# First loads in quarters, late weights loaded in pieces, shared scale chains, a product kept in DRAM, and a shorter Gram sum

### What does this kernel compute?

```python
# x: (32, 256, 512) fp32; adj: (256, 256) fp32, sparse with its diagonal
h = relu(layernorm(x));  x = x + L0(h)      # attention over 512 columns, wm = adj
h = relu(layernorm(x));  x = x + L13(h, lang1, grav1, V1, O1)
h = relu(layernorm(x));  x = x + einsum('bnf,nm->bmf', h, adj * adj) + bias
h = relu(layernorm(x));  x = x + L13(h, lang3, grav3, V3, O3)

def L13(h, W_lang, W_grav, W_V, W_O):       # all four W are 512 x 512 fp32
    z_l, z_g, v = h @ W_lang.T, h @ W_grav.T, h @ W_V.T
    zn = z_l / max(norm(z_l), EPS)
    A_l = max(zn @ zn.T, 0) * not_eye
    d2 = max(sq + sq.T - 2 * z_g @ z_g.T, 0)          # sq: row sums of z_g * z_g
    A_g = exp(-d2 / (2 * sigma**2)) * not_eye
    K = w_l * row_stochastic(A_l * adj) + (1 - w_l) * row_stochastic(A_g * adj)
    return K @ v @ W_O.T
```

### What does the change do?

It has five parts beside a new ORDER on every engine.

1. First loads: adj is issued first and on another queue; the transposed adj is no longer loaded but made by four transposes on TensorE; the first halves of V1 and O1 come as quarters; the order of the loads is new. The warm-up is gone.
2. The layer 3 matrices lang3, grav3 and vo3 are loaded twice in pieces of 128 rows (256 KB) through two small tiles, once for the maxima (LX) and once to be split (LS). vo3 is stored to DRAM for this.
3. Scale chains are shared: four sets in place of seven. The late set's maxima are brought together through DRAM.
4. The square of adj is made and split on GpSimd and ScalarE, not on VectorE and ScalarE.
5. In layers 1 and 3 the Gram sum of lang computes one off-diagonal block whole, so one of its four transposes by the unit matrix falls away, and K x V orders its products so that V's low half is waited for last.

```diff
 ORDER = {
     "load": """
-        a0X W0M0 W1M0 W0M1 W1M1 b0X W0B W2M0 W2M1 W3M0 W3M1 W4M0 W4M1 W5M0 W5M1 W6M0 W6M1 W7M0 W7M1 A0X B0X""",
+        W0A W0Q0 W1Q0 a0X b0X W0Q1 W1Q1 W2M0 W2M1 W0M1 W1M1 W3M0 W3M1 W5LX0 W4M0 W4M1 W5M0 W5M1 W5LX1 W5LX2
+        W5LX3 W6LX0 W6LX1 A0X W6LX2 W6LX3 W4VO0 W4VO1 W4LX0 W4LX1 W4LX2 W4LX3 W3BC B0X W0B W5LS0 W5LS1 W5LS2
+        W5LS3 W6LS0 W6LS1 W6LS2 W6LS3 W4LS0 W4LS1 W4LS2 W4LS3""",
...
-        W0WU W0MR W3PF0 W3PF1 W3PF2 W3PR0 W3PR1 W1MR W3PR2 W3PR3 W2MR a0QA a0AH0 a0AH1 W3MR b0QA b0AH0 b0AH1
+        W0MR W0TA W3PF1 W3PF2 W3PF0 W3PS0 W3PS2 W3PS1 a0QA a0AH0 a0AH1 W3PR0 a0QK W3PR1 W3PR2 W1MR W3PR3
...
-        MATS = ["adj", "qk", "lang1", "grav1", "vo1", "lang3", "grav3", "vo3"]
-        SCALE_SETS = [["adj", "qk"]] + [[name] for name in MATS[2:]]
+        MATS = ["adj", "qk", "lang1", "grav1", "vo1", "vo3", "lang3", "grav3"]
+        SCALE_SETS = [["adj", "qk"], ["lang1", "grav1"], ["vo1"], ["vo3", "lang3", "grav3"]]
...
+            def load_late(kind):
+
+                def step(s, j, k, part):
+
+                    name = MATS[k + 1]
+                    n = LATE_LOADS.index(of_matrix(kind, name, part))
+                    if n > 1:
+                        last = LATE_LOADS[n - 2]
+                        m, p = MATS[int(last[1]) + 1], int(last[-1])
+                        if last[2:4] == "LX" and kind == "LS":
+                            sp.wait_ge(scaled, LATE_SET + 1)
+                        elif last[2:4] == "LX":
+                            sp.wait_ge(*max_of(of_matrix("MX", m, p)))
+                        else:
+                            sp.wait_ge(*low_of(m, p))
+                    if name == "vo3":
+                        sp.wait_ge(vo1_quarter_or_vo3_stored, 16 * 4)
+                    sp.dma_start(late_tile[n % 2][:], late_matrices[name][part * P:(part + 1) * P, :]).then_inc(
+                        late_landed[n % 2], 16)
+                return step
...
                     for et in range(DT):
                         pe.matmul(to[:, 0:C], u[s][0][:, et, 0:P], once_and_twice(s, hi, et), start=False,
                                   stop=False, skip_group_check=True)
-                    for nt in range(CT):
+                    for et in range(DT):
+                        pe.matmul(to[:, 0:C], u2[s][:, et, 0:P], u[s][1][:, et, :], start=False, stop=False,
+                                  skip_group_check=True)
+                    if which == "grav":
...
+                    else:
+                        for et in range(DT):
+                            pe.matmul(to[:, P:C], u[s][1][:, et, 0:P], u2[s][:, et, P:C], start=False,
+                                      stop=False, skip_group_check=True)
                         for et in range(DT):
-                            mm = pe.matmul(to[:, nt * C:(nt + 1) * C], u2[s][:, et, nt * P:(nt + 1) * P],
-                                           u[s][1][:, et, :], start=False, stop=False, skip_group_check=True)
+                            mm = pe.matmul(to[:, C + P:2 * C], u2[s][:, et, P:C], u[s][1][:, et, P:C], start=False,
+                                           stop=False, skip_group_check=True)
...
                         for mt in range(CT):
+                            if which == "lang" and (nt, mt) == (0, 1):
+                                continue
...
                 if part == 0:
+                    pe.wait_ge(kth_done[s], kth_done.at(j, li + 1))
+                    pe.wait_ge(vh_done[s], vh_done.at(j, 2 * li + 2))
+                    product(0, 0, 0, start=True)
+                    pe.wait_ge(ktl_done[s], ktl_done.at(j, li + 1))
+                    product(0, 1, 0)
+                    pe.wait_ge(vl_done[s], vl_done.at(j, 2 * li + 1))
+                    product(1, 0, 0, start=True)
+                    product(1, 1, 0)
+                else:
                     pe.wait_ge(vl_done[s], vl_done.at(j, 2 * li + 2))
-                    pe.wait_ge(kth_done[s], kth_done.at(j, li + 1))
-                else:
-                    pe.wait_ge(ktl_done[s], ktl_done.at(j, li + 1))
...
-            def warm_up(s, j, layer, n):
-
-                pe.wait_ge(consts_made, 3)
-                for k in range(34):
-                    pe.transpose(bank[1][2][:, 0:P], ident[:], ident[:])
+            def turn_adj(s, j, k, n):
+
+                pe.wait_ge(pool_made, 3)
+                pe.wait_ge(adj_landed, 16)
+                for ct in range(CT):
+                    for ot in range(CT):
+                        mm = pe.transpose(adjT_ps[:, ct, ot * P:(ot + 1) * P], adj_sb[:, ot, ct * P:(ct + 1) * P],
+                                          ident[:])
+                mm.then_inc(adjT_turned, 1)
...
             def find_max(s, j, k, n):
 
+                name = MATS[k + 1]
+                if parts_of(name) == 4:
+                    b, count = late_load(name, "LX", n)
+                    dve.wait_ge(late_landed[b], count)
+                    data = late_tile[b][:]
...
+            def adj_square(s, j, layer, n):
+
+                pool.wait_ge(scaled, 1)
+                pool.tensor_scalar(adj_scaled, adj_sb[:], s_of("adj"), None, ALU.mult).then_inc(pool_made, 1)
+                pool.wait_ge(pool_made, made_by_pool("W0SQ")[1] - 1)
+                pool.tensor_tensor(adj_squared, adj_scaled, adj_scaled, ALU.mult).then_inc(pool_made, 1)
```

More of the change, by code:

```diff
@@ L265, in once_and_twice @@
             return every[:, begin:begin + 2 * step].rearrange("p (t n) -> p t n", t=2)[:, :, 0:P]
-        diag = both("diag", [P, 2, CT, P])
+        diag = sb("diag", [P, CT, P])
+        late_tile = [sb(f"late_tile_{k}", [P, N]) for k in range(2)]
+        late_rows = sb("late_rows", [P, P * 3])
         dgl = both("dgl", [P, CT])
@@ L368, in build @@
             "o3": [words(E_pair[1][:]).rearrange("p (t n) -> p t n", t=4)[:, 2 * k:2 * k + 2, :] for k in range(2)],
-            "lang3": pieces(words(h_pair[1][:]), words(hT_pair[1][:])),
-            "grav3": pieces(words(zz[1][:, 2:4]), words(zz[1][:, 4:6])),
         }
-        adjT_f = flat(uv[1][:])[:, 0:CT * C].rearrange("p (t c) -> p t c", t=CT)
+        adjT_ps = bank[0][1][:].rearrange("p (t c) -> p t c", t=CT)
         adj_scaled, adj_squared = [flat(xs[1][:])[:, k * CT * C:(k + 1) * CT * C].rearrange("p (t c) -> p t c", t=CT)
                                    for k in range(2)]
[L376 to L379, removed]
+        product = {"vo1": pieces(flat(r12[1][:]), flat(uv[1][:])),
+                   "vo3": pieces(words(h_pair[1][:]), words(hT_pair[1][:]))}
+        late_landed = [one(f"late_landed_{k}") for k in range(2)]
+        w_landed = {"lang1": one("lang1_landed"), "grav1": one("grav1_landed")}
+        abs_max_dram = nc.dram_tensor("late_abs_max", (P * 3,), F32, kind="Internal").ap()
+        vo3_dram = nc.dram_tensor("late_vo3", (N, N), F32, kind="Internal").ap()
+        vo1_quarter_or_vo3_stored = one("vo1_quarter_or_vo3_stored")
+        late_matrices = {"vo3": vo3_dram, "lang3": matrices["lang3"], "grav3": matrices["grav3"]}
         vo_landed = {name: one(f"factors_of_{name}_landed") for name in ("vo1", "vo3")}
-        vo1_half_landed = one("vo1_half_landed")
+        vo1_quarter_landed = one("vo1_quarter_landed")
         c_landed = one("c_landed")
-        v_landed = one("v_landed")
-        consts_made = one("consts_made")
+        adj_landed = one("adj_landed")
+        adjT_turned = one("adjT_turned")
+        pool_made = one("pool_made")
         max_found = one("max_found")
@@ L389, in build @@
         adj_lo = one("adj_lo")
-        squared = one("squared")
         vo_ps = one("vo_ps")
@@ L398, in build, with of_matrix, counted, made_by_pool @@
         biased = signal("biased", CT)
[L400 to L408, removed]
+        def of_matrix(step, name, half):
+            return f"W{MATS.index(name) - 1}{step}{half}"
+        def counted(engine, step, gives):
+            done = ORDER[engine].split()
+            return sum(gives.get(d[0] + d[2:].rstrip("0123456789"), 0) for d in done[:done.index(step) + 1])
+        POOL_GIVES = {"WCO": 5, "WOF": 1, "WSQ": 2, "WSL": 1}
+        def made_by_pool(step):
+            return pool_made, counted("pool", step, POOL_GIVES)
+        def max_of(step):
+            return max_found, counted("dve", step, {"WMX": 1, "WMF": 1})
+        def high_of(name, part):
+            return w_hi, counted("act", of_matrix("HI", name, part), {"WHI": 1})
+        def low_of(name, part):
+            return w_lo, counted("dve", of_matrix("LO", name, part), {"WLO": 1})
+        def parts_of(name):
+            return 4 if name in late_matrices else 2
+        LATE_LOADS = [step for step in ORDER["load"].split() if step[2:4] in ("LX", "LS")]
+        def late_load(name, step, part):
+            n = LATE_LOADS.index(of_matrix(step, name, part))
+            return n % 2, 16 * (n // 2 + 1 + (step == "LS"))
+        max_bank = bank[1][3]
         def product_bank(tile):
```

(77 more changed lines are left out.)

236 lines of the change are left out of this document (121 added, 115 removed).

### Where does the old version spend its time?

The page is one execution under the profiler, slowest core; times in us unless marked ns, Lnnn a source line. Parts: engine busy times, 40 slices in busy tenths (PEclk is TensorE's granted clock), DMA queues, the critical chain, the costliest instruction groups (busy, mean ns, idle before and its releaser), DMA issues.

```text
span 313.1 us, 5345 instructions; the slowest of 8 cores (309.4 to 313.1 us)
## 1 busy us (share of the span) xinstructions
PE 286.0 (91%) x2078; PEld 205.0 (65%) x2078; DVE 230.9 (74%) x630; ACT 161.2 (51%) x282; POOL 35.5 (11%) x58
## 2 busy tenths in 40 slices
PE   7197898899899999899999999999999899889995
PEld 7143654648777777567978757788676567668742
DVE  0267999999999698986869884674739765847483
ACT  1054477699545936578657632436326351463350
POOL 1120000010012002424100000110005101420000
PEclk9879979999999999999999999999999999999999
DMA  6999700020020000000000001100000000000003
GB/s 148 310 264 324 257 7 0 2 68 2 0 70 0 2 0 2 1 2 0 2 1 2 0 1 69 67 2 2 0 0 3 0 3 0 0 2 0 2 0 135
DMA packets 7449, 13.71 MB, mean 44 GB/s; under 512 B 640, under 2 KB 1152, under 8 KB 7424
## 3 DMA queue, kind: packets, MB, share of 16 engines
q1 hardware_dynamic: 5584, 10.75, 11.1%
q10 hardware_dynamic: 1840, 2.63, 2.5%
HBM read 11.28 MB, written 2.10 MB: 43 GB/s over the span
## 4 chain that ended last, share of the span: by engine, by line
PE 52%; DVE 28%; DMA 6%; ACT 5%; issue 3%; POOL 2%; SPq 2%; DVEq 0%; ACTq 0%
PE bank_b L583 12%; PE bank_a L583 9%; DMA hT_a<-lang 6%; PE bank_a L655 6%; PE bank_b L655 5%; PE bank_b L468 4%; DVE part_max L1181 4%; PE bank_a L468 3%; DVE stats_a L956 2%; PE bank_b L611 2%; DVE w_lang_l L1229 2%; DVE w_vo_l L1229 2%; DVE h_a L980 1%; ACT t_ln_a L760 1%; PE bank_b L724 1%
## 5 line engine op out<-in xcount | busy, mean ns | idle before, releaser
L583 PE MATMUL bank_a<-hT_a,w_grav_h 128*128 128x256 f16 x128 | 22.0, 273 | 1.0 <-ACT hT_a L839 1.0
L583 PE MATMUL bank_b<-hT_b,w_grav_h 128*128 128x256 f16 x128 | 21.9, 272 | 0.0
L583 PE MATMUL bank_a<-hT_a,w_lang_h 128*128 128x256 f16 x128 | 21.8, 273 | 0.0
L583 PE MATMUL bank_b<-hT_b,w_lang_h 128*128 128x256 f16 x128 | 21.8, 273 | 0.0
L655 PE MATMUL bank_a<-w_vo_h,hT_a 128*128 128x512 f16 x64 | 21.2, 379 | 0.0
L655 PE MATMUL bank_b<-w_vo_h,hT_b 128*128 128x512 f16 x64 | 21.0, 379 | 0.0
L848 ACT ACTIVATE zz_a<-bank_a 128x512 f16<-128x512 f32 x16 | 9.5, 592 | 17.9 <-PE bank_a L583 17.9
L848 ACT ACTIVATE zz_b<-bank_b 128x512 f16<-128x512 f32 x16 | 9.3, 590 | 16.6 <-PE bank_b L583 16.6
L1277 POOL TENSOR_TENSOR rstd_a<-var_in_a,minus_half 128x2 f32<-128x2 f32 x8 | 6.2, 770 | 98.8 <-DVE var_in_a L967 98.8
L1050 DVE SCALAR_TENSOR_TENSOR zz_a<-bank_a,zz_a 128x512 f16<-128x512 f32 x16 | 11.0, 685 | 5.6 <-ACT zz_a L848 5.6
L1277 POOL TENSOR_TENSOR rstd_b<-var_in_b,minus_half 128x2 f32<-128x2 f32 x8 | 6.1, 767 | 75.1 <-DVE var_in_b L967 75.1
(11 more groups left out here) (308 smaller groups left out, 794.6 us busy)
## 6 DMA issues: line engine op xcount, KB each, us to landing
zz_b<-grav SPq DMA_DIRECT2D x3, 512.0 KB, 11.7
xin_a<-x SPq DMA_DIRECT2D x2, 512.0 KB, 5.0
zz_a<-o SPq DMA_DIRECT2D x2, 512.0 KB, 13.5
xin_b<-x SPq DMA_DIRECT2D x2, 512.0 KB, 9.1
E_b<-v SPq DMA_DIRECT2D x2, 512.0 KB, 12.5
E_b<-o SPq DMA_DIRECT2D x2, 512.0 KB, 14.4
out<-xs_a ACTq DMA_DIRECT2D x4, 256.0 KB, 2.7
out<-xs_b ACTq DMA_DIRECT2D x4, 256.0 KB, 2.2
```

Of the source, the lines that this page charges most:

```text
L583: mm = pe.matmul(to, w[a][:, dt, et * P:(et + 1) * P], hT[s][part][:, dt, :], start=part == 0 and b == 0 and e == 0 and n == 0, stop=part ...
```

### How fast was the old version?

| | before |
|---|---|
| device time, median of 3 runs | 332.96 us (332.87 to 333.32) |
| span of the profiled execution, slowest core | 313.1 us |
| spans of the 8 cores | 309.4 to 313.1 us |
| mean granted TensorE clock, cores | 0.984 to 0.989 |
| TensorE matmul busy | 286.0 us, 91% |
| VectorE busy | 230.9 us, 74% |
| ScalarE busy | 161.2 us, 51% |
| GpSimd busy | 35.5 us, 11% |
| moved by DMA | 13.71 MB |

### What was expected?

It took the first transfers to bound the kernel before 25 us, VectorE from 25 to 100 us, and TensorE as full afterwards. 11.3 + 2 - 5 + 0.9, about 9 us, gave 324 us, range 316.5 to 331 us.

### Did it help?

Run time went down by 9.7%.

| | before | after |
|---|---|---|
| device time, median | 333.13 us (332.87 to 333.32) | 300.32 us (300.19 to 300.40) |
| ratio, 95% interval | | 0.903 (0.899 to 0.908) |
| span of the profiled execution, slowest core | 313.1 us | 298.4 us |
| device time less that span | 20.0 us | 1.9 us |
| TensorE matmul busy; idle (span less busy) | 286.0; 27.1 us | 277.0; 21.4 us |

The device time fell by 32.8 us, the spans of the two profiled executions only by 14.7 us. The spans of the timed executions of the kernel before are not on record. That these did too is inferred. So 0.903 holds two things: the shorter schedule, and that clock.

The account below looks back on a forecast made before the run.

Parts of the forecast that it names:

- Step one, the base: Whole kernel: the forecast savings, about 9 us in sum, are taken off a device time of 333 us.
- Step two: VectorE, 25 to 100 us: busy 71.9 of 75 us and holding most of the chain; 11.3 us of work leave it.
- Step three: Kernel start: earlier adj and x, with less else in the queues, may bring the start forward by some 2 us.
- Step four: Maxima wait for pieces through two tiles, vo3 goes through DRAM, late pieces hold back the samples: minus 5 us.
- That the warm-up may go unpunished: TensorE before 100 us: its work is 83 us with the warm-up, which goes, and it can follow VectorE's gain.
- The 0.9 us for the eight transposes: Behind 100 us: four remaining pairs of layers shed one transpose each per sample, eight times 0.11 us.
- The rival: Late second loads of layer 3 weights hold both samples on VectorE, 12 us or more; colder TensorE; 335 us; slower 0.10.

### Why the prediction of 324 us was wrong

**The direction was right, the time was 23.7 us too high and outside the range of 316.5 to 331 us.** The time fell from 333.1 to 300.3 us. Two causes make up the 32.8 us. The larger, about 18 us, is a granted TensorE clock: run again, the kernel before took 331 us or so only where some cores had a mean clock of 0.9 or less (in the one profiled case 0.81 for more than 150 us), and the profiled execution of 313.1 us had 0.984 to 0.989 on all cores. That the timed executions were of the slower kind is inferred from their times. The smaller is the schedule, 14.7 us shorter (spans 313.1 and 298.4 us).

**The main cause in the schedule is when TensorE begins the first sample.** In the kernel before TensorE waits for adj, does the whole fp32 product of V1 and O1, whose last factors come late, and only then the first sample's q and k, at 33.6 us, though their input was ready at 22.2 us; in the kernel after it begins them at 14.9 us. With three of the product's four tiles put back ahead of that sample in the kernel after, and nothing else changed, the span grew by 12.5 us to 310.9 us, and first and last K of the run came 9.8 and 10.2 us late. The loads are the second half of it: with the first loads alone put back in their old order the span grew by 5.9 us, as the input of the first sample was complete only at 21.4 us. The two overlap (12.5 and 5.9 are more than 14.7 together); that this is so because both act on the same start is a reading, as no run puts back both. The gain is idle time of TensorE: with its warm-up left out the kernel before kept its span (314.1 us), 278.5 us busy and 35.6 us idle, and the kernel after has 277.0 and 21.4 us. What is not shown is that order and loads would bring it alone. The one run with a new order in the kernel before, all else kept, was slower by 21 us of span, because that order put a new wait in TensorE's way.

**Step one, the base, failed.** The prediction took its terms off 333 us although the trace it read them from had a span of 313.1 us. Some 18 of the 23.7 us lie here; the other 5.5 are in the terms, 9.2 us forecast and 14.7 us measured. Run once more, the kernel before took 332.8 us with four of eight cores at a granted clock of 0.81 from about 28 us to past 180 us, and spans up to 330.7 us; its other four cores had a mean clock of 0.98 to 0.99 and at most 314.6 us. On other chips the same kernel had medians of 317.1 and 317.9 us. Taken off 315 us, the span with 2 us added, the predicted 9 us would have given 306 us. The Trainium skill, in "TensorE: Matmul & The Clock Gate", section "Seeing it yourself", tells of a current limiter that takes a whole die to 13/16 of the clock once three of its cores run dense matmuls. 13/16 is 0.81, as the rows have it, but here it was cores 0, 1, 6 and 7, two out of each group of four, and it ended with the matmuls still going on. That the change itself makes this clock rarer isn't shown: the kernel after had one execution of four at 324.4 us, with two cores at 0.88, and without its warm-up the kernel before still had three executions of five at 333 to 334 us.

**Step two, "VectorE is the limit from 25 to 100 us, and 11.3 us leave it", failed.** VectorE was busy for 71.9 of 75 us there, and most of the chain lay on it, but a full engine in a fixed order also holds work that can wait. With all maxima, scales and parts of layer 3's matrices left out of the kernel before, 16 us of VectorE's work, and the clock kept up by leaving the product in, VectorE had a quarter of its time free from 40 to 60 us. The time fell by 0.7% (0.993, 0.990 to 0.996), the first K came 3.3 us earlier, and VectorE's part of the chain from 25 to 100 us fell from 55.6 to 15.6 us while TensorE's rose from 13.2 to 39.7: the limit had only changed its place. So the term of 11.3 us was worth 3 us at most. And the change didn't even empty that stretch: VectorE is still busy for 69.3 of 75 us after it, since the work behind it has moved up. Two parts of the term, the square of adj on GpSimd and the shared scale chains of layer 1, were not tried alone.

**Step three, "adj and x come earlier, some 2 us", was too small, and its larger neighbour was missing.** The earlier loads are worth 5.9 us, as measured with the old ones put back. The order of TensorE, worth up to 12.5 us, has no term at all. Together they brought the first sample's q and k 17.7 us and its first K 21.1 us forward. The prediction looked at when adj and x land, and never at what stands ahead of the first sample in TensorE's order, which the diff shows in its first lines: the steps W3PR0 to W3PR3, the larger part of the product, stand before a0QA, the first sample's first step, in the old, and behind it in the new.

**Step four, "minus 5 us for pieces that come late", was wrong.** Leaving the whole of layer 3's preparation out of the kernel after changed nothing (299.98 against 300.32 us, span 298.4 us both). One load of a piece of grav3 stands in core 2's chain with 4.9 us, and yet nothing comes sooner without it: on that core the first K was written at 87.0 us without the preparation and at 86.5 us with it, and the second sample's at 111.7 and 111.8 us. In that run, too, TensorE's clock sank to 0.74 between 40 and 60 us, so a small price of the pieces may hide behind it.

That the forecast gain of 9 us lies near the 14.7 us of the schedule is therefore luck: its largest term is worth 3 us at most, its loss didn't come, and what brought the gain stood in it with 2 us.

**The warm-up and the transposes.** That the warm-up may go unpunished was right: out of the kernel before it left the span at 314.1 us, and put back into the kernel after it added at most 2.4 us. The 0.9 us for the eight transposes, and K x V's new order, were not tried alone; TensorE's busy time fell by 1.5 us in all beside the warm-up (278.5 to 277.0 us).

**The rival, late pieces and a colder TensorE at 335 us, did not come.** TensorE was colder at the start, but for little: without the warm-up its first six fp32 products took 4.32 us, and 2.74 us with it. After that the row has 1.00 in every window to 290 us. An order under which TensorE idled for 9.3 us behind lang1's maximum, in the kernel before, did go that way: the clock was 0.76 from 20 to 40 us and the kernel took 336.4 us.

### What carries over to other kernels?

Before terms are taken off a device time, hold it against the span of the profile; a difference of 20 us is a cause of its own, and the granted clock of every core is the first place to look. In a kernel of fixed orders, ask what the engine that limits the long stretch does before its first useful step, and how long the input of that step has been ready: a delay of 9.8 us put in there was still 10.2 us at the end, 270 us later, while 16 us taken off a VectorE that looked full brought three at most. Move the orders of all engines together: one small step that waits stops everything behind it, and moving the first sample ahead with an order that held up lang1's maximum cost 21 us.

### What did the runs show of the hardware?

- The granted clock can fall to 0.81 on some cores for more than 150 us, in the same program in which other executions keep the full clock, and this made 316 us into 333 us. Where only some of the eight cores had a low mean clock (0.91 or less), they were always whole pairs: 0 and 1, 2 and 3, 4 and 5, 6 and 7, alone or several together. It differed by chip: on one the kernel before took 330.9 us or more in all of eleven executions, on another it took 314.9 to 318.4 us in 13 of 17.
- Taking work off TensorE can be worth nothing because the clock goes with it: without vo3's product the mean clock from 40 to 60 us was 0.66, with it 1.00. The Trainium skill says in "TensorE: Matmul & The Clock Gate", section "What's actually happening", that the idle state is the throttled one and activity releases it; the two rows agree with that.
- The profile's clock row can read 1.00 where TensorE is not at full speed: with no warm-up, the first fp32 product of 128x512 took 1.22 us and later ones 0.59 us, under a row of 1.00 throughout. Durations of equal instructions decide.
